# Decoder layer (windowed attention, feature attention, gated low-rank feed-forward): unit 0 projected in float32, context in two transfers, values two periods ahead, mean-free weights and new ends

## The diff under test

Unit 0's q and k are projected by single float32 matmuls, straight from x and the weights as they land (the weights in two transfers), with no high and low parts; so the count of the splits of pieces moves (`split`). The context comes in two transfers, and two of its four products move behind the projections of unit 1. Values are projected two in each of periods 0 and 1 and one in the others, two units ahead, into two more banks and into the tile of the feature mix, and the loads of their weights move with them. The dense weight (with the identity for the residual) and the low-rank B have their means over the outputs taken out once, so that the last norm needs no subtraction of the mean, and the shift is gone. The comparisons of the gates are done for all tiles of a part at once. In the last units, the output projections, the feed-forward of tiles 2 and 3, transposes and copies are put in another order, the last output projection is done in halves, and the output of tile 6 is issued by ScalarE's queue.

```diff
-        x_first = rope[:, 0:2, :]
+        x_first = rope[:, 2:4, :]
...
         def pair_vals(u):
-            return vals[:, :].rearrange("p (a b m n) -> p a b m n", a=2, b=2, m=2)[:, u // 2 % 2, u % 2, :, :]
+            place = vals[:, :] if u < 4 else mix_T[:, :, :, :].rearrange("p b k n -> p (b k n)")
+            return place.rearrange("p (a b m n) -> p a b m n", a=2, b=2, m=2)[:, u // 2 % 2, u % 2, :, :]
 
         def values_of(p):
 
-            return p if p < 7 else p + 1 if p == 7 else p + 2
-
-        def more_values(p):
-
-            return {6: 7, 7: 9}.get(p)
...
+        bank_vals = {1: bank_y[0], 3: bank_y[1]}
...
+        V_AT = {-1: 1, 0: 2, 1: 3, 3: 4, 4: 5, 6: 6, 7: 7}
 
         def loads_vo(u):
             return half(u) == 0
+
+        def split(u):
+
+            return u // 2 + u % 2
...
             def load_qk(u):
-                wait(sp, lo_done[u % 2], u // 2)
+                if u == 2:
+                    sp.wait_ge(k_ready, 1)
+                else:
+                    wait(sp, lo_done[u % 2], split(u) - 1)
...
-            sp.dma_start(ctx_sb, ctx_T).then_inc(ctx_in, 16)
+            sp.dma_start(ctx_sb[:, 0:PAIR], ctx_T[:, 0:PAIR]).then_inc(ctx_in, 16)
+            sp.dma_start(ctx_sb[:, PAIR:TOK], ctx_T[:, PAIR:TOK]).then_inc(ctx2_in, 16)
...
+            load_v(2)
...
-                for _ in range(10):
+                for _ in range(8):
                     pe.matmul(bank_v[:, 0:P], average[:, :], average[:, :], start=True, stop=True)
 
             def first_projections():
-                pe.wait_ge(hi_done[0], 1)
-                for k in range(KT):
-                    for x, done in ((x_hi, xhi_done), (x_lo, xlo_done)):
-                        pe.wait_ge(done, k + 1)
-                        for what, dst in enumerate((bank_q, bank_k)):
-                            pe.matmul(dst[:, :], qk_hi[:, 0, what, k, :], x[:, k, tokens(0)],
-                                      start=(k == 0 and x is x_hi), stop=False)
-                pe.wait_ge(lo_done[0], 1)
+
+                raw = stage[:, 0, :].rearrange("p (a k n) -> p a k n", a=2, k=KT)
                 for what, (dst, ready) in enumerate(((bank_q, q_ready), (bank_k, k_ready))):
+                    pe.wait_ge(first_in[what], 16)
                     for k in range(KT):
-                        mm = pe.matmul(dst[:, :], qk_lo[:, 0, what, k, :], x_hi[:, k, tokens(0)],
-                                       start=False, stop=(k == KT - 1))
+                        pe.wait_ge(xT_in[k], 16)
+                        mm = pe.matmul(dst[:, :], raw[:, what, k, :], x_first[:, k, :],
+                                       start=(k == 0), stop=(k == KT - 1))
                     mm.then_inc(ready, 1)
 
             def q_project(u):
-                pe.wait_ge(lo_done[u % 2], u // 2 + 1)
+                pe.wait_ge(lo_done[u % 2], split(u))
+                if u == 1:
+                    pe.wait_ge(xhi_done, KT)
+                    pe.wait_ge(xlo_done, KT)
                 if u == HALF:
                     pe.wait_ge(x2lo_done, 1)
                 wait(pe, q_scaled, u)
...
+                if n in bank_vals or n == 0:
+                    pe.wait_ge(xproj_copied, 4 if n == 0 else 2)
+                else:
+                    wait(pe, v_copied, n)
...
+                    mm = out_project_half(u, m)
                 mm.then_inc(y_ready, 1)
+
+            def out_project_half(u, m):
+                g, b, pair = group(u), u % 2, u // 2 % 2
+                pe.wait_ge(head_done, 2 * (u // 2) + 2)
+                c = b * SEQ + m * P
+                for j in range(2):
+                    slot = 2 * pair + j
+                    rhs = [o_part(w, g)[:, j * DM:(j + 1) * DM] for w in (o_hi, o_lo)]
+                    mm = three_passes(bank_y[b][:, m * DM:(m + 1) * DM],
+                                      (head_hi[:, slot, c:c + P], head_lo[:, slot, c:c + P]), rhs,
+                                      g == 0 and m == 0 and j == 0, g == GROUPS - 1 and m == 1 and j == 1,
+                                      skip_group_check=True)
+                return mm
...
+                if n >= 2:
+                    pe.wait_ge(ctx2_in, 16)
...
+                if part == B0:
+                    pe.wait_ge(weight_centred, KT + 1)
...
             first_projections()
-            for n in range(4):
-                cross_project(n)
+            cross_project(0)
+            cross_project(1)
             q_project(1)
             k_project(1)
+            cross_project(2)
+            cross_project(3)
             pe.wait_ge(mask_in, 32)
             for p in range(UNITS - 2):
                 scores(p)
                 if p >= 1:
                     bank_v_free(p - 1)
-                v_project(values_of(p))
+                for n in values_of(p):
...
             scores(UNITS - 2)
             transposes(UNITS - 3)
+            pe.wait_ge(v_copied, UNITS)
+            lora_transposes(B1)
             out_project(UNITS - 6)
+            out_project(UNITS - 5)
             scores(UNITS - 1)
             attend(UNITS - 3)
-            out_project(UNITS - 5)
             transposes(UNITS - 2)
-            out_project(UNITS - 4)
+            feed_forward(B1)
             attend(UNITS - 2)
             transposes(UNITS - 1)
-            pe.wait_ge(v_copied, UNITS)
-            lora_transposes(B1)
+            out_project(UNITS - 4)
             out_project(UNITS - 3)
             attend(UNITS - 1)
-            feed_forward(B1)
             out_project(UNITS - 2)
-            out_project(UNITS - 1)
-
-            pe.wait_ge(x3_summed, end(B1))
+            out_project_half(UNITS - 1, 0)
             x1_transposes(T4)
             pe.wait_ge(masked_done, 2 * UNITS)
             x1_transposes(T5)
+            out_project_half(UNITS - 1, 1).then_inc(y_ready, 1)
+
+            cross_mix(T4)
             pe.wait_ge(head_done, UNITS)
             x1_transposes(T6)
-            cross_mix(T4)
             x1_transposes(T7)
-            pe.wait_ge(v_copied, UNITS)
+            pe.wait_ge(x3_summed, end(B1))
...
             dense(T5, 0)
-            dense(T6, 0)
             lora_transposes(T4)
             lora_transposes(T5)
+            dense(T6, 0)
             dense(T7, 0)
...
-                dve.tensor_scalar(acc[:, i, :], summed, moments[:, 2, i, 0:1], rstd[:, 2, i:i + 1],
-                                  ALU.subtract, ALU.mult).then_inc(done, 1)
+                dve.tensor_scalar(acc[:, i, :], summed, rstd[:, 2, i:i + 1], None, ALU.mult).then_inc(done, 1)
+
+            def sum_weights():
+                dve.wait_ge(own_added, KT)
+                dve.tensor_reduce(fsum[:, 0:KT], ffn_w[:, :, 0:DM], AX.X, ALU.add).then_inc(weight_sums, 1)
+                dve.tensor_reduce(fsum[:, KT:KT + 1], lora_b[:, :], AX.X, ALU.add).then_inc(weight_sums, 1)
...
-                for t in range(i, z):
-                    other = logit[:, t - i, :].unsqueeze(1).to_broadcast([P, e8, e8])
-                    mine = logit[:, t - i, :].unsqueeze(2).to_broadcast([P, e8, e8])
-                    larger, equal = before[:, t, :, 0, :], before[:, t, :, 1, :]
-                    compared = counted_gate(dve.tensor_tensor(equal, other, mine, ALU.is_equal))
-                    dve.tensor_tensor(larger, other, mine, ALU.is_gt)
-                for t in range(i, z):
-                    equal = before[:, t, :, 1, :]
-                    if t == i:
-                        dve.wait_ge(gate_step, compared)
-                    made = counted_gate(dve.tensor_tensor(
-                        equal, equal, tri[:, :].rearrange("p (e f) -> p e f", f=e8), ALU.mult))
+                other = logit.unsqueeze(2).to_broadcast([P, n, e8, e8])
+                mine = logit.unsqueeze(3).to_broadcast([P, n, e8, e8])
+                larger, equal = before[:, i:z, :, 0, :], before[:, i:z, :, 1, :]
+                compared = counted_gate(dve.tensor_tensor(equal, other, mine, ALU.is_equal))
+                dve.tensor_tensor(larger, other, mine, ALU.is_gt)
+                first = tri[:, :].rearrange("p (e f) -> p e f", f=e8).unsqueeze(1).to_broadcast([P, n, e8, e8])
+                dve.wait_ge(gate_step, compared)
+                made = counted_gate(dve.tensor_tensor(equal, equal, first, ALU.mult))
...
             head_low(UNITS - 2)
+            ln3_sums(B1)
             head_low(UNITS - 1)
-            add_attention(T4)
-            add_attention(T5)
-            ln3_sums(B1)
-            add_attention(T6)
-            add_attention(T7)
-            ln1_sums(T4)
-            ln1_sums(T5)
-            ln1_sums(T6)
-            ln1_sums(T7)
+            for part in (T4, T5, T6, T7):
+                add_attention(part)
+            for part in (T4, T5, T6, T7):
+                ln1_sums(part)
...
-                act.wait_ge(ln_shift, end(part))
+                act.wait_ge(ln_rstd[2], end(part))
                 for m in range(part[0], end(part)):
```

(126 more changed lines are left out.)

11 lines of the change are left out of this document (1 added, 10 removed).

## The program it belongs to

```python
def reference(x, ctx_1024, w_qkv, w_o, Wq, bq, Wk, bk, weight, gate_w, A_w, B_w):
    # 1. attention: 16 heads of 128, rotary q and k, causal window of 64
    q, k, v = split(x @ w_qkv.T); q, k = rope(q, k)
    att = softmax(where(valid, q @ k.T * 128 ** -0.5, -inf))
    x = layernorm(x + (att @ v) @ w_o.T)
    # 2. a second attention over features: ctx_1024 gives a 256x256 mix for each batch
    energy = (ctx @ Wq.T + bq) @ (ctx @ Wk.T + bk).T
    x = layernorm(x + einsum('bln,bmn->blm', x, softmax(energy)))
    # 3. dense layer plus 8 low-rank experts, the 2 with the largest gates chosen
    cw = top2_weights(softmax(x @ gate_w.T))
    x = layernorm(x + x @ weight.T + 16.0 * einsum('bser,eor->bso', (x @ A_w.T) * cw, B_w))
    return x
```

## Where the time went without the edit

| what | value |
|---|---|
| time, median of three | 316.98 us |
| profiled execution: its time, its span | 317.03 us, 315.0 us |
| matrix engine (PE) busy | 304.2 us, 97% |
| VectorE (DVE), ScalarE (ACT), GpSimd (POOL) busy | 78%, 68%, 52% |
| granted clock of the matrix engine, mean | 0.995 |
| share of PE in the chain that ended last | 55% |
| one steady period (scores of a unit at 150.75 us, the next at 158.97) | 8.22 us |

### Its profile

How to read it: one execution, slowest core, us unless ns; L and a number is a source line. 1 busy time by engine, 2 the same in 40 slices (tenths; PEclk the granted TensorE clock), 3 DMA queues, 4 the chain that set the end, 5 groups by cost and what they waited for, 6 DMA issues and landing times.

```text
span 315.0 us, 6054 instructions
## 1 busy us (share of the span) xinstructions
PE 304.2 (97%) x1860; PEld 273.3 (87%) x1860; DVE 245.9 (78%) x847; ACT 214.5 (68%) x683; POOL 163.8 (52%) x164
## 2 busy tenths in 40 slices
PE   7989999999999999999999999999999999989992
PEld 6679888999998998898999998899899988989881
DVE  3798887878988888777778898878877897681673
ACT  3558777776778886776766656777665657677362
POOL 2646668686474656667674543434444550440223
PEclk9999999999999999999999999999999999999997
DMA  7552131242070212121010100011111100000001
GB/s 254 171 135 68 34 102 67 102 116 91 3 261 6 69 35 69 33 69 33 35 35 33 35 33 21 15 34 35 33 34 35 35 2 0 1 2 0 33 36 67
DMA packets 9807, 17.92 MB, mean 57 GB/s; under 512 B 1200, under 2 KB 2480, under 8 KB 9648
## 3 DMA queue, kind: packets, MB, share of 16 engines
q1 hardware_dynamic: 9632, 17.28, 17.4%
q10 hardware_dynamic: 144, 0.26, 0.2%
HBM read 16.49 MB, written 1.05 MB: 56 GB/s over the span
## 4 chain that ended last, share of the span: by engine, by line
PE 55%; DVE 5%; ACT 5%; issue 3%; POOL 2%; POOLq 0%; ACTq 0%; DVEq 0%
PE bank_y L302 9%; PE bank_q L302 7%; PE bank_v L302 7%; PE bank_k L302 7%; PE bank_o L414 4%; PE bank_s L384 4%; PE bank_o L416 3%; PE bank_s L382 3%; ACT probs L953 2%; PE bank_v L481 1%; PE bank_o L399 1%; PE bank_o L400 1%; PE bank_v L511 1%; DVE rope L673 1%; DVE rope L675 1%
## 5 line engine op out<-in xcount | busy, mean ns | idle before, releaser
L1171 POOL TENSOR_TENSOR qk_lo<-stage,qk_hi 128x512 fp32r<-128x512 f32 x32 | 41.3, 1289 | 114.0 <-ACT qk_hi L917 114.0
L953 ACT ACTIVATE probs<-masked,nmin 128x128 f32<-128x128 f32 x128 | 50.4, 395 | 62.5 <-issue 30.4
L686 DVE CUSTOM_DVE_ANT_0 masked<-bank_s,mask 64x128 f32<-64x128 f32 (+1 forms) x192 | 50.3, 287 | 1.4
L1187 POOL TENSOR_TENSOR qr<-rope 128x512 f32<-128x512 f32 x32 | 41.4, 1294 | 4.7 <-DVE rope L675 4.7
L1187 POOL TENSOR_TENSOR kr<-rope 128x512 f32<-128x512 f32 x32 | 41.4, 1295 | 3.2 <-DVE rope L675 3.2
L963 ACT ACTIVATE probs<-probs,rinv 128x128 f32<-128x128 f32 x128 | 40.8, 390 | 1.7 <-DVE rinv L707 1.2
L302 PE MATMUL bank_y<-o_hi,head_hi 128*128 128x256 f32 x128 | 36.7, 287 | 0.1
L302 PE MATMUL bank_y<-o_hi,head_lo 128*128 128x256 f32 x128 | 36.2, 283 | 0.0
L302 PE MATMUL bank_y<-o_lo,head_hi 128*128 128x256 f32 x128 | 36.1, 282 | 0.0
L302 PE MATMUL bank_v<-v_hi,x_hi 128*128 128x512 f32 (+1 forms) x80 | 31.9, 398 | 0.0
L384 PE MATMUL bank_s<-kr,qr 128*128 128x192 f32 x128 | 31.4, 327 | 0.0
(11 more groups left out here) (202 smaller groups left out, 864.5 us busy)
## 6 DMA issues: line engine op xcount, KB each, us to landing
stage<-w_qk_dram SPq DMA_DIRECT2D x31, 256.0 KB, 2.8
stage<-w_v_dram SPq DMA_DIRECT2D x8, 256.0 KB, 2.8
stage<-w_o_dram SPq DMA_DIRECT2D x8, 256.0 KB, 3.8
acc<-x_nat_dram SPq DMA_DIRECT2D x1, 1024.0 KB, 7.1
rope<-x_T_dram SPq DMA_DIRECT2D x2, 256.0 KB, 4.1
acc<-ctx_T_dram SPq DMA_DIRECT2D x1, 512.0 KB, 5.1
acc<-x_T_dram SPq DMA_DIRECT2D x1, 512.0 KB, 4.8
out_dram<-acc SPq DMA_DIRECT2D x2, 256.0 KB, 2.5
```

The source lines that it names most:

```text
L686: return dve.tensor_tensor_reduce(cols(masked[rows, b, o:o + S0]), scored, cols(mask[rows, o:o + S0]), -SCALE, 3e38, ALU.add, ALU.min, nmi ...
L953: last = act.activation(probs[:, u % 2, b, o], masked[:, b, o], ACT.Exp, bias=nmin[:, b, c:c + 1], scale=-1.0, accum_out=rsum[:, 2 * b + c ...
L1171: pool.tensor_tensor(qk_part(qk_lo, u), staged(u % 2), qk_part(qk_hi, u).bitcast(F32), ALU.subtract).then_inc(lo_done[u % 2], 1)
L1187: pool.tensor_tensor(dst[:, u % 2, :], rope[:, n, :], rope[:, n + 1, :], ALU.add).then_inc(rotated, 1)
```

## Forecast, written ahead of the run

The prediction took the matrix engine, busy 97% of the span, as the bound. Head 0, first periods 1.3, last scores 0.7 and tail 1.5 sum to 3.5 us: 317.0 to 313.5 us, range 311.3 to 315.9.

## Timing with the edit

New time over old: 1.005, so close to no change.

| | before | after |
|---|---|---|
| time, median of 5 runs | 316.98 us | 318.67 us (318.59 to 318.78) |
| ratio to before, 95% interval | | 1.005 [1.0037, 1.0063] |
| profiled execution: its time, its span | 317.03, 315.0 us | 318.59, 316.7 us |
| matrix engine busy | 304.2 us | 305.5 us |
| first scores start | 15.24 us | 15.71 us |

The change makes the kernel 1.69 us slower. The table already cuts the loss up: 1.36 us are there by unit 18 (head and values), 0.67 us more by unit 30, and between the masks of unit 30 and the end 0.33 us come back.

The account below looks back on a forecast made before the run.

Parts of the forecast that it names:

- The matrix engine bounds this kernel: Whole kernel: matrix engine busy 97% of the span, so gains come only where it waits or the order is loose.
- These periods hold slack, 1.3 us gained: First periods: value projections moved from periods 6 and 7 into 0 and 1 fall mostly into slack, 1.3 us gained.
- Head, worth 0: Head: first scores stay at about 15.3 us despite float32 products and moved context products, worth 0 (-0.8 to +0.4).
- The way to a loss that was named: First periods: two more value copies on ScalarE stretch each by 1 us through period 4, about 318 us; slower 0.09.
- Centring the weights is off the path: Later periods: centring the weights runs there off the path, with no term of its own in the sum.
- The 0.8 us wait for the last masks is filled, 0.7 us gained: Last scores: output projections moved ahead fill the 0.8 us wait for the masked scores, 0.7 us gained.
- Tail, 1.5 us: Tail: sooner normalisation, second issuing queue, shorter gate chain, half output projection and later waits, together 1.5 us gained.

## Looking back

### Why the prediction was wrong

A gain of 3.5 us was forecast, and a loss of 1.69 us came. The main cause, shown by undoing it alone: two value projections (2.8 us of matrix work) were moved from periods 6 and 7, where they cost nothing, to periods 0 and 1, where the matrix engine holds up VectorE. With the values put back the kernel took 317.16 us against 317.01 us for the kernel before, so 1.5 of the 1.69 us were gone. The weight sums and the new order of the last units cost 0.65 and 0.75 us more, and the last steps gave 1.0 us back (by the traces). Below, the masks of a unit are VectorE's first instructions on its scores, and a step is the time from the masks of one unit to those of the next.

- **"The matrix engine bounds this kernel" was the step that failed.** It was read from the 97% of busy time. From unit 5 to unit 11 the pace is set by VectorE's loop: masks of a unit, 0.95 us of waiting for its exponentials, the reciprocal, a small piece, scaling of q and k (6 instructions of 0.69 us), a low part, and the next masks; in period 6 it also waits 1.02 us for GpSimd. Its steps in periods 5 to 7 were 8.91, 9.34 and 8.77 us before and 8.93, 9.31 and 8.75 us after. When most of the second values of periods 6 and 7 were simply left out of the kernel before (about 2.3 us less matrix work), it took 316.95 us against 317.01 us: nothing gained. The Trainium skill, page "Perfetto Trace Analysis", section "Identifying the Most-Contended Engine", says that the matmul busy share is not a good measure of how close the matrix engine is to its roofline, because pipelined instructions look smaller in the trace. Here the share misled the other way: PE was shown busy for 40.00 us of 40 (60 to 100 us, kernel before) in a stretch where work taken from it gained nothing.
- **"These periods hold slack, 1.3 us gained".** The slack in period 0 was real, the 0.92 us wait for the low part of unit 2, but it was counted for the values although the new head takes it away by itself. With the old head the second value of period 0 made the masks of unit 1 0.10 us later, with the new head 1.04 us. Period 1 had no slack: it took 7.67 us before and 9.11 us after, 1.44 us more, which is one whole value projection, and VectorE's step there grew by 1.0 us with either head. The 8.0 us of period 2 were read as slack of PE, and were mostly VectorE's step (8.08 us between its masks), which matrix work may fill but not shorten. The masks of unit 2 came 1.76 us late; period 3 gave 0.51 us of that back, and from unit 5 to unit 11 the lateness stayed at 1.21 to 1.27 us (1.36 us by unit 18).
- **"Head, worth 0".** The first scores came 0.47 us late (15.71 us), behind two context products that start at 14.00 and 14.85 us, and the first masks 0.89 us late. With the values as before this costs nothing: the masks of unit 5 then start 0.23 us earlier than with the old head. With the new values the masks of unit 5 start 0.69 us later than with the old head. The four combinations of head and values give the reason: the new head and the second value of period 0 both take away the same 0.92 us wait, and it can be gained only once.
- **The way to a loss that was named.** The prediction put a loss at about 318 us, if two more value copies on ScalarE stretched every period through 4 by 1 us. The time came out near that by another way. VectorE waited for the matrix engine's q (1.30 and 0.87 us in periods 0 and 1), and its steps in periods 1 to 4 were 9.08, 8.07, 8.08 and 8.43 us after 8.06, 8.08, 8.59 and 8.42 us before: only period 1 was stretched.
- **"Centring the weights is off the path".** Wrong: the two sums on VectorE (0.66 and 0.41 us) lengthened its step in period 18 from 8.37 to 9.28 us. Without sums and centring the kernel took 0.65 us less of a loss (318.05 us against 317.01 us for before). VectorE's 78% of busy time is not slack where its gaps are waits for exponentials of the same unit.
- **"The 0.8 us wait for the last masks is filled, 0.7 us gained".** The wait was filled and the gain did not come. The feed-forward of tiles 2 and 3 (dense and low-rank) that had stood between the last attention product and the output projections had been moved ahead, and there the engine now waited 1.41 us for the low part of the head. With the order of before the 0.78 us wait came back, the long one went, and the kernel took 0.75 us less of a loss (318.00 against 317.06 us).
- **"Tail, 1.5 us".** Right in kind, too large: 1.00 us. From the last low-rank product to the end the kernel took 6.73 us before and 5.91 us after, 0.82 us. The last ScalarE normalisation starts 0.03 us after rstd, the factor of the norm, is done (0.40 us before, with the shift between them), and rstd itself comes 0.30 us sooner after that product, since GpSimd has no shifts to make for tiles 4 and 5 first. The 0.15 us that are left hold a shorter normalisation (0.47 for 0.56 us), so the second issuing queue, put at 0.3 us, can have given about 0.06 us at most; no run isolates it. From the mix of tile 7 to the last low-rank product the new order of the copies and the fewer gate operations gave 0.18 us (9.23 to 9.05 us), where 0.5 us was said. The half output projection, put at 0.3 us with later waits, stands in the reordered stretch, which as a whole lost 0.67 us; its own share was not measured.

The sum by the two traces: head and values +1.36 us (masks of unit 18), weights +0.67 us (to unit 30), the order of the last units +0.67 us (scores of unit 30 to the mix of tile 7: 23.94 to 24.61 us), last steps -1.00 us: +1.70 us, measured in spans as +1.7. With head, values and order all as before the rest of the change took 316.76 us against 317.06 us, 0.30 us faster. That is 2.0 us less than the whole change, where undoing values, head and order one at a time gave 1.5, 0.69 and 0.75 us, 3.0 us in sum: most of the difference is the wait that head and values share.

What stays open: another place for the weight sums was not tried, nor was a kernel with the new head and the values and the order as before. An estimate for that one is 316.4 us, the 317.16 us with the values put back less the 0.75 us that the old order gave.

### What to carry to other kernels

In a loop that several engines run in step, take the start times of one repeating instruction on each engine and compare the steps. Then take work away from the engine that looks full: if the steps stay as long, as here with 2.3 us of matrix work left out, that engine does not set the pace, whatever its busy share says. Work moved out of such a period gains nothing, and costs wherever it is put down without a gap. Two changes that count on the same wait gain from it once. A wait that is filled with later work is worth something only if that work was not itself covering a wait.

### What the runs showed of the hardware

VectorE's subtraction for the second low part of x took 1.33 us in the kernel before, while GpSimd ran a subtraction over two tensors from SBUF (5.55 to 6.96 us), and 0.69 us in the kernel after, where GpSimd was idle then. First the timeline of before, then that of after:

```profile
5.55 1.41 POOL L1171 TENSOR_TENSOR qk_lo<-stage,qk_hi 128x512 fp32r<-128x512 f32 x1 [5.13 <-ACT qk_hi L917]
...
6.19 1.33 DVE L734 TENSOR_TENSOR x_lo<-rope,x_hi 128x512 fp32r<-128x512 f32 x1 [0.38 <-ACT x_hi L1102]
```

```profile
6.51 0.69 DVE L759 TENSOR_TENSOR x_lo<-rope,x_hi 128x512 fp32r<-128x512 f32 x1 [0.93 <-ACT x_hi L1122]
```

The Trainium skill, page "GPSIMD Engine Reference", section "8. Key points", says that GpSimd shares its SBUF interfaces with VectorE, with contention where VectorE has two SBUF inputs. The traces agree, with 1.33 against 0.69 us; the long one ended 0.56 us after GpSimd's subtraction did. In all eight profiled kernels it is so: 1.17 to 1.33 us in the four with the old head, 0.69 us in the four with the new one. An instruction of VectorE with one input from PSUM was not longer beside GpSimd: the scaling of q at 14.08 us in the kernel before took 0.69 us while GpSimd added the rotated halves of k (13.20 to 14.50 us).
